# A macaron layer on eight cores: the broadcast of the bias rows at the start, and where the first down-weight chunks of a half are loaded

## What was changed

First, the three broadcasts at the start go through the helper `bcast_row`. Each loads its row just before its matmuls, all three use one destination (DSBC), and from the second on the sync queue and VectorE wait for the store of the one before. The order is bq, bkv, down scale. Second, the block that loaded the first four down chunks of a half ahead of its gate/up slabs, in the phases after the first, is gone; those chunks are loaded where their matmuls stand, like the others. Third, `preload_B` waits for two more semaphores, and ScalarE no longer waits for the last broadcast matmul and for the stores before the first phase.

```diff
--- before.py
+++ after.py
@@ -339,50 +339,25 @@
             b.bank_set(range(ps_off // 512, (ps_off + width + 511) // 512),
                        "vbc", b.n("vbc"))
 
-        b.op("sync", lambda E: E.dma_start(
-            out=arf[0:1, XS0:XS0 + D], in_=d_dsr), incs=[("cld", 16)], dma=True)
-        b.op("sync", lambda E: E.dma_start(
-            out=arf[0:1, XS1:XS1 + D], in_=d_bq), incs=[("cld", 16)], dma=True)
-        b.op("sync", lambda E: E.dma_start(
-            out=arf[0:1, Y0:Y0 + KVW], in_=d_bkv), incs=[("cld", 16)], dma=True)
-        b.op("vector", lambda E: E.memset(
-            arf[0:1, TMP:TMP + 128], 1.0), incs=[("von", 1)])
-        b.wait("tensor", "cld", b.n("cld"))
-        b.wait("tensor", "von", b.n("von"))
-        ones_ap = arf[0:1, TMP:TMP + 128]
-
-        def _bc_build(row_off, width, dst_off, scale, dram_row):
-            nmm = (width + 511) // 512
-            b.bank_wait("tensor", range((width + 511) // 512))
-            for j in range(nmm):
-                w = min(512, width - j * 512)
-                b.op("tensor", lambda E, j=j, w=w, row_off=row_off: E.matmul(
-                    ps[:, j * 512:j * 512 + w], ones_ap,
-                    arf[0:1, row_off + j * 512:row_off + j * 512 + w],
-                    start=True, stop=True),
-                    incs=([("pbc", 1)] if j == nmm - 1 else []))
-            b.wait("vector", "pbc", b.n("pbc"))
-            b.wait("vector", "bst", b.n("bst"))
-            if scale is None:
-                b.op("vector", lambda E, width=width, dst_off=dst_off:
-                     E.tensor_copy(arf[:, dst_off:dst_off + width],
-                                   ps[:, 0:width]), incs=[("vbc", 1)])
-            else:
-                b.op("vector", lambda E, width=width, dst_off=dst_off:
-                     E.tensor_scalar_mul(arf[:, dst_off:dst_off + width],
-                                         ps[:, 0:width], scale),
-                     incs=[("vbc", 1)])
-            b.bank_set(range((width + 511) // 512), "vbc", b.n("vbc"))
-            b.wait("sync", "vbc", b.n("vbc"))
-            b.op("sync", lambda E, width=width, dst_off=dst_off,
-                 dram_row=dram_row: E.dma_start(
-                     out=dram_row[:, 0:width],
-                     in_=arf[:, dst_off:dst_off + width]),
-                 incs=[("bst", 16)], dma=True)
-
-        _bc_build(XS1, D, DSBC, None, d_bc[0])
-        _bc_build(XS0, D, DSBC, 0.5, d_bc[1])
-        _bc_build(Y0, KVW, XS0, None, d_bc[2])
+        bcast_row(d_bq, D, 0, DSBC, None)
+        b.wait("sync", "vbc", b.n("vbc"))
+        b.op("sync", lambda E: E.dma_start(out=d_bc[0][:, 0:D],
+                                           in_=arf[:, DSBC:DSBC + D]),
+             incs=[("bst", 16)], dma=True)
+        bcast_row(d_bkv, KVW, 0, DSBC, None,
+                  extra_sync_waits=[("bst", b.n("bst"))],
+                  extra_vec_waits=[("bst", b.n("bst"))])
+        b.wait("sync", "vbc", b.n("vbc"))
+        b.op("sync", lambda E: E.dma_start(out=d_bc[2][:, 0:KVW],
+                                           in_=arf[:, DSBC:DSBC + KVW]),
+             incs=[("bst", 16)], dma=True)
+        bcast_row(d_dsr, D, 0, DSBC, 0.5,
+                  extra_sync_waits=[("bst", b.n("bst"))],
+                  extra_vec_waits=[("bst", b.n("bst"))])
+        b.wait("sync", "vbc", b.n("vbc"))
+        b.op("sync", lambda E: E.dma_start(out=d_bc[1][:, 0:D],
+                                           in_=arf[:, DSBC:DSBC + D]),
+             incs=[("bst", 16)], dma=True)
         b.wait("gpsimd", "xinit", 32)
         b.barrier()
 
@@ -583,34 +558,6 @@
                 b.mark(f"gu{half}")
                 hh_base = b.n("vhh")
                 flush_base_prev_half = b.n("vfl")
-                if not is_int:
-                    chunkwb = b.aux.setdefault("dch_wb", {})
-                    preload = b.aux.setdefault("dpre", {})
-                    nch0 = b.n("dch")
-                    _chl = [(hq, ch) for _t in range((NSUB + 3) // 4)
-                            for hq in range(4)
-                            for ch in range(max(1, ICH // 2))]
-                    for i, (hq, ch) in enumerate(_chl[:4]):
-                        idx = nch0 + i
-                        slot = idx % 4
-                        soff = slot * 2 * D4
-                        ics = ([2 * ch, 2 * ch + 1] if ICH >= 2 else [0])
-                        nsl = len(ics)
-                        src_b = d_dwb[half, hq].rearrange(
-                            "(cc p) h -> p cc h", p=128)[
-                            :, ics[0]:ics[0] + nsl, :]
-                        dstw = wd[:, soff:soff + nsl * D4].rearrange(
-                            "p (cc h) -> p cc h", h=D4)
-                        if idx >= 4:
-                            b.wait("sync", "dpe", idx - 3)
-                        wbprev = chunkwb.get(idx - 4)
-                        if wbprev is not None:
-                            b.wait("sync", wbprev[0], wbprev[1])
-                        chunkwb[idx] = None
-                        b.op("sync", lambda E, src_b=src_b, dstw=dstw:
-                             E.dma_start(out=dstw, in_=src_b),
-                             incs=[(f"dld{slot}", 16)], dma=True)
-                        preload[idx] = b.n(f"dld{slot}")
                 for ic in range(ICH):
                     icg = half * ICH + ic
                     par = ic % 2
@@ -786,29 +733,21 @@
                                      incs=[(f"dwb{slot}", 16)], dma=True)
                                 chunkwb[nch] = (f"dwb{slot}", b.n(f"dwb{slot}"))
                             else:
-                                pre = b.aux.setdefault("dpre", {}).pop(nch,
-                                                                       None)
-                                if pre is not None:
-                                    b.wait("tensor", f"dld{slot}", pre)
-                                else:
-                                    if is_int and tq == 1 and hq == 0 \
-                                            and ch == 0:
-                                        for sl in range(4):
-                                            b.wait("sync", f"dwb{sl}",
-                                                   b.n(f"dwb{sl}"))
-                                    if nch >= 4:
-                                        b.wait("sync", "dpe", nch - 3)
-                                        wbprev = chunkwb.get(nch - 4)
-                                        if wbprev is not None:
-                                            b.wait("sync", wbprev[0],
-                                                   wbprev[1])
-                                    chunkwb[nch] = None
-                                    b.op("sync", lambda E, src_b=src_b,
-                                         dstw=dstw: E.dma_start(
-                                             out=dstw, in_=src_b),
-                                         incs=[(f"dld{slot}", 16)], dma=True)
-                                    b.wait("tensor", f"dld{slot}",
-                                           b.n(f"dld{slot}"))
+                                if is_int and tq == 1 and hq == 0 and ch == 0:
+                                    for sl in range(4):
+                                        b.wait("sync", f"dwb{sl}",
+                                               b.n(f"dwb{sl}"))
+                                if nch >= 4:
+                                    b.wait("sync", "dpe", nch - 3)
+                                    wbprev = chunkwb.get(nch - 4)
+                                    if wbprev is not None:
+                                        b.wait("sync", wbprev[0], wbprev[1])
+                                chunkwb[nch] = None
+                                b.op("sync", lambda E, src_b=src_b, dstw=dstw:
+                                     E.dma_start(out=dstw, in_=src_b),
+                                     incs=[(f"dld{slot}", 16)], dma=True)
+                                b.wait("tensor", f"dld{slot}",
+                                       b.n(f"dld{slot}"))
                             if nch == dstart_chunk:
                                 b.wait("tensor", "vhh", hh_done)
                             for jj, ic in enumerate(ics):
@@ -887,7 +826,8 @@
         def preload_B():
             for s in ("gdq", "udq", "ddq"):
                 b.wait("gpsimd", s, b.n(s))
-            for s in ("gil0", "gil1", "uil0", "uil1", "dil0", "dil1"):
+            for s in ("gil0", "gil1", "uil0", "uil1",
+                      "dil0", "dil1", "dil2", "dil3"):
                 b.wait("gpsimd", s, b.n(s))
             for k in range(KC):
                 b.op("gpsimd", lambda E, k=k: E.dma_start(
@@ -1076,8 +1016,6 @@
 
         b.wait("scalar", "xinit", 32)
         b.wait("scalar", "cld", b.n("cld"))
-        b.wait("scalar", "pbc", b.n("pbc"))
-        b.wait("scalar", "bst", b.n("bst"))
```

## The program it belongs to

```python
def ffn(h):                        # called twice
    Wg, Wu, Wd = ((W - 128) * scale[:, None] for W, scale in ...)
    return (silu(h @ Wg.T) * (h @ Wu.T)) @ Wd.T

def attn(h):                       # softmax over a last axis of size 1
    q = (h @ Wq + bq).reshape(B, L, 4, 8, 64)
    kv = (h @ Wkv + bkv).reshape(B, L, 4, 2, 64)
    scores = einsum('blghd,blgd->blgh', q, k)[..., None] / 8
    return (softmax(scores, -1) * v[:, :, :, None, :]).reshape(B, L, 2048)

x = x + 0.5 * ffn(layernorm(x))
x = x + attn(layernorm(x))
x = x + 0.5 * ffn(layernorm(x))
```

## Where the time went without the edit

| | us |
|---|---|
| two timed runs | 6894.82, 6988.65 (median 6941.74) |
| the profiled execution | 6889.42 |
| its span (slowest core) | 6887.5 (cores 6823.1 to 6887.5) |
| TensorE matmul busy | 5811.1 (84%) |
| TensorE L680 on the chain that ended last | 51% |
| TensorE L831 on that chain | 19% |
| down-weight loads WD<-dwb on that chain | 7% |
| int32 down-weight loads ARF<-dwt on it | 4% |

### Its profile

The page is one execution under the profiler, slowest core; times in us unless marked ns, Lnnn a source line. Parts: engine busy times, 40 slices in busy tenths (PEclk is TensorE's granted clock), DMA queues, the critical chain, the costliest instruction groups (busy, mean ns, idle before and its releaser), DMA issues.

```text
span 6887.5 us, 68406 instructions; the slowest of 8 cores (6823.1 to 6887.5 us)
## 1 busy us (share of the span) xinstructions
PE 5811.1 (84%) x26642; PEld 2602.9 (38%) x26642; DVE 932.0 (14%) x1500; ACT 817.2 (12%) x750; POOL 488.1 (7%) x582
## 2 busy tenths in 40 slices
PE   1699689975799989998755379999998799989998
PEld 0344234432344434443322134444443344434443
DVE  0200000011210000002233320001002200000000
ACT  0333303333000000000001010000000000000000
POOL 0000210012100010000120100010000000010001
PEclk9999999998899999999877689999999899999999
DMA  7466977668722373227531422264217522472247
GB/s 151 164 233 209 259 185 241 228 206 246 170 84 76 92 157 104 77 80 182 119 55 43 94 74 77 67 168 126 77 65 184 131 77 77 108 174 77 77 108 158
DMA packets 435712, 909.08 MB, mean 132 GB/s; under 512 B 36931, under 2 KB 268483, under 8 KB 410052
## 3 DMA queue, kind: packets, MB, share of 16 engines
q1 hardware_dynamic: 355750, 642.54, 31.0%
q0 software_dynamic: 72736, 211.85, 14.6%
q10 hardware_dynamic: 6912, 50.33, 2.2%
HBM read 728.16 MB, written 203.69 MB: 135 GB/s over the span
## 4 chain that ended last, share of the span: by engine, by line
PE 74%; DMA 16%; DVE 4%; issue 2%; ACT 2%; another core or an unknown queue 2%; DVEq 0%; POOL 0%; ACTq 0%; SPq 0%; POOLq 0%
PE PS L680 51%; PE PS L831 19%; DMA WD<-dwb 7%; DMA ARF<-dwt 4%; PE PS L981 3%; DMA xo<-ARF 3%; DVE ST L411 1%; DMA ARF<-xo 1%; PE PS L950 1%; DVE YT L483 1%; ACT ARF L456 1%; ACT WD L776 1%; DVE ARF L853 0%; DVE ARF L1057 0%
## 5 line engine op out<-in xcount | busy, mean ns | idle before, releaser
L831 PE MATMUL PS<-WD,ARB 128*128 128x512 bf16 x8192 | 1874.7, 388 | 365.9 <-ACT WD L776 162.9
L680 PE MATMUL PS<-YT,WG 128*128 128x512 bf16 x8192 | 1828.2, 382 | 35.6 <-DMA WG<-gwb 21.8
L680 PE MATMUL PS<-YT,WU 128*128 128x512 bf16 x8192 | 1809.9, 379 | 0.0
L831 PEld LDWEIGHTS PS<-WD,ARB 128*128 128x128 bf16 x8192 | 796.5, 99 | 1440.6 <-issue 586.1
L680 PEld LDWEIGHTS PS<-YT,WG 128*128 128x128 bf16 x8192 | 805.3, 98 | 1017.2 <-issue 63.4
L680 PEld LDWEIGHTS PS<-YT,WU 128*128 128x128 bf16 x8192 | 801.5, 98 | 966.6
L705 DVE SCALAR_TENSOR_TENSOR ARB<-ARF,CON,PS 128x1024 bf16<-128x1024 f32 x256 | 327.8, 1280 | 3216.6 <-PE PS L680 3216.6
L694 ACT ACTIVATE ARF<-PS,CON 128x1024 f32<-128x1024 f32 x256 | 285.2, 1114 | 3719.3 <-PE PS L680 3719.2
L867 POOL DMA_DIRECT2D xo<-ARF x256 | 223.9, 944 | 4610.6 <-DVE ARF L853 4425.0
L472 PE MATMUL PS<-CON,ARF 128*128 128x128 bf16 x768 | 84.9, 285 | 541.4 <-ACT ARF L456 436.6
L853 DVE TENSOR_TENSOR ARF<-PS,ARF 128x512 f32<-128x512 f32 x256 | 177.1, 692 | 2001.8 <-PE PS L831 1585.2
(11 more groups left out here) (42 smaller groups left out, 579.1 us busy)
## 6 DMA issues: line engine op xcount, KB each, us to landing
WD<-dwb SPq DMA_DIRECT2D x896, 256.0 KB, 3.6
WG<-gwb SPq DMA_DIRECT2D x192, 512.0 KB, 3.2
WU<-uwb SPq DMA_DIRECT2D x192, 512.0 KB, 3.2
ARB<-gwt SPq DMA_DIRECT2D x64, 1024.0 KB, 8.0
ARB<-uwt SPq DMA_DIRECT2D x64, 1024.0 KB, 10.4
ARF<-dwt SPq DMA_DIRECT2D x256, 256.0 KB, 4.7
xo<-ARF POOLq DMA_DIRECT2D x256, 256.0 KB, 7.7
ARF<-xo ACTq DMA_DIRECT2D x48, 1024.0 KB, 5.1
```

Of the source, the lines that this page charges most:

```text
L680: wring=wring, soff=soff: E.matmul(dst[:, j * 512:j * 512 + w], wring[:, soff + k * 128: soff + (k + 1) * 128], yt[:, k * TILE + j * 512: ...
L831: jj=jj, tsv=tsv, ic=ic: E.matmul(psd, arb[:, ic * TILE + tsv * 128: ic * TILE + tsv * 128 + 128], wd[:, soff + jj * D4: soff + (jj + 1) * ...
```

## A guess before measuring

TensorE was taken to set the pace in the feed-forward phases where the change acts, except at second-half starts. Terms: -20 (gaps) + 5 (start) = -15 us, 0.2% of the span; predicted 6890 us, range 6850 to 6970.

## Timing with the edit

The edit hardly moved the run time (-0.34%).

| | before | after |
|---|---|---|
| median of all timed runs, us | 6896.02 (15 runs) | 6874.42 (16 runs) |
| profiled execution, us | 6889.42 | 6864.09 |
| its span on the slowest core, us | 6887.5 | 6862.5 |
| its spans over the 8 cores, us | 6823.1 to 6887.5 | 6808.7 to 6862.5 |
| ratio of times, 95% interval | | 0.9966 [0.9951, 0.9981] |

The kernel became 0.34% faster, which on 6889 us is 23 us (13 to 34 us over the interval). In some executions one die or both ran at a lower granted clock, whatever the kernel; the ratios leave them out, and of a profile in which one die was so disturbed only cores 0 to 3 are read.

A forecast was written before the change was run, and what follows sets the result against it.

The forecast's parts named there:

- TensorE's idle gap ahead of each of the three second halves with bf16 weights closes: Start of second feed-forward halves: gate slab no longer queued behind four down loads; nearly all of 21.8 us idle goes, about -20 us.
- Nothing else changes in the feed-forward halves: Feed-forward phases where the change acts: TensorE sets the pace except at second-half starts; no further term in the sum.
- The boundaries between tiles end on LayerNorm transposes and stay: First half of a tile: gaps end on the LayerNorm transposes, not on a slab, and stay; no term in the sum.
- The start costs 5 us: Kernel start: each broadcast waits for the store before it and its own row load; 138.39 becomes about 143 us, +5 us.
- the way to 6990 us: Start: row loads held by the copy of x, each some tens of us; time about 6990 us; no chance of its own.
- The first down loads are not late where they now stand: Behind the last up slab: four down loads issued some 29 us before the down phase, no later than needed; counted 0.

## Review

### Why the prediction was right, and where it was lucky

The forecast was 15 us less and a time of 6890 us in 6850 to 6970; measured were a ratio of 0.9966 [0.9951, 0.9981], 23 us, and a median of 6874.42 us. That this lies in the range says little: the range was 120 us wide, five times the effect, and its middle value of 6890 us was no lower than the profiled run before (6889.42 us), so it did not carry the 15 us. The main cause of the gain is that the first gate slab (512 KB of gate weights) of each half no longer stands behind four down-weight loads in the sync queue. These had to wait for the last down chunks of the phase before, and all that came after them in program order waited too. With that block of loads removed and the old start kept, the kernel took 0.9968 [0.9941, 0.9995] of its time. With the same loads kept but issued behind the first slabs, the gaps closed as well (the wait from the last down to the first gate matmul fell from 5.4 us to none). So for the gaps the order did it, not the traffic.

*TensorE's idle gap ahead of each of the three second halves with bf16 weights closes, 20 us in all.* The mechanism was right, the size too large. It was read from one core: there the gaps were 6.73, 8.00 and 7.04 us, while the median over all cores and boundaries is 5.4, so three give 16 us.

*Nothing else changes in the feed-forward halves.* The sum had no term for what a gap does to the matmuls behind it; that failed, and it hid 6 us. A gap costs more than its length: behind it the granted clock was 0.55 in a 5 us stretch, and 14 matmuls ran where 25 do without the gap. The gate/up part took 446.0 us and now takes 444.0, three times. That it is the idle engine was shown by filling the gap with 22 needless matmuls: the slab came no earlier, yet gate/up took 444.0 us, and in 11 of 12 boundaries the clock was 1.00 at once, with 187 to 299 GB/s of DMA traffic beside it, where the kernel before had 191 to 303. The Trainium skill, page TensorE: Matmul & The Clock Gate, section The HAM clock gate, says that an idle TensorE is gated to 1.2 GHz and a busy one runs at 2.4 GHz; this case agrees, with a granted clock down to 0.50 and matmul steps of 427 ns behind the gaps, and 1.00 and 216 ns otherwise. The cost could have been read in the trace before: the row of the first matmuls behind one gap had 17 in 5.11 us, where a row at the end of a gate/up part in the same trace had 32 in 7.07 us.

*The boundaries between tiles end on LayerNorm transposes and stay.* This failed too, and hid the largest missing term. They do end on the transposes, but the transposes end on a chain that begins with a store which adds a result to the output in DRAM. VectorE waited for it 10.9 us in feed-forward 2 and 11.3 in feed-forward 1 before, and waits 5.0 and 5.3 after, by the median over the cores. On the slowest core it was 12.78 us, with 3 MB of weight loads issued around the store, and 4.65 us. From the last down to the first gate matmul it was 41.6 us and is 34.9; in feed-forward 1 44.1 and 37.9: 13 us in all. With the early loads kept but issued behind the slabs the two are 35.6 and 40.4 us, so this comes in the main from when the loads go out. The Trainium skill, page DMA: Bandwidth & Descriptors, section Issuing engines are not separate DMA queues, says that transfers issued by different engines run on the same 16 DMA engines and interleave. The trace agrees: four stores of GpSimd took a median of 13.6 us from issue to landing beside the loads of the sync queue, and 5.8 us after.

*The start costs 5 us, for three row broadcasts that now wait for one another.* The chain was right, step by step: the load of x was forecast at about 143 us and went out at 142.76, and the row loads took 1.7 and 2.0 us for 2.2. The size was low by 2 us. The load of x, which had no term, now goes out together with four int32 slabs of 1 MB and took 14.5 us on the slowest core, where it took 10.9; that the slabs are the reason was not tested. The first gate matmul came 7.3 us later by the median over the cores; with the new start alone it was 9.0 us later, and the gaps were as before. That the row loads would be held by the copy of x once more, the way to 6990 us that the forecast named, did not happen.

*The first down loads are not late where they now stand, behind the last up slab.* Right: the down phase starts behind the same 1.78 us wait on VectorE in both, and the eight down phases together took 2251.0 us before and 2244.0 after by the median over the cores.

The sum by the traces: -16 (gaps) - 6 (clock) - 13 (tile boundaries) + 7 (start) = -28 us, within the 13 to 34 us of the interval. The forecast of -15 missed two gains, 19 us together, and was 4 us too high on one gain and 2 us too low on the one loss. The 5 us between this sum and the measured 23 stay open. They are no more than scatter can make: the int32 down phases of feed-forward 1, where the loads were not changed, vary by more than that from core to core (in its first half 321.8 to 335.0 us before, 323.9 to 343.1 after), and the slowest core sets the time.

### What to carry to other kernels

In a queue that issues in program order, a prefetch that waits for a buffer delays everything behind it: put first what is needed first and can already go, and the prefetch after it. Here that was worth 5.4 us of idle time in each of three halves. Price an idle gap of TensorE by its length and by the matmuls that follow at the lower clock. Before calling a boundary unaffected, follow the wait that ends it back to its first DMA, and ask what else is issued around that DMA. And read gaps on all cores, not only on the slowest.

### What the runs showed of the hardware that was not expected

- Idle gaps of 4.5 to 8.0 us ahead of the second halves were followed every time by 6 to 13 slow matmul steps, most of 427 ns, and 2 us of extra time; the granted clock had a mean of 0.50 to 0.74 in the 5 us behind them. With matmuls filled in, up to 2.84 us of idleness was left without a single slow step in some cases (core 1), and 2.98 us with eight in another.
- A 256 KB accumulating store held VectorE for 12.78 us when 3 MB of loads from another queue were issued around it, 2 MB of them gate and up slabs, and for 4.65 us when the last of these slabs was issued 6.6 us ahead of it. Over all cores and both boundaries it was 8.8 to 13.3 us against 3.9 to 7.0.
